# A state-space scan in chunks of 64 tokens instead of 128, on eight cores

## The diff under test

The scan works on half blocks of 64 tokens. The two halves of a block lie on partitions 0 to 63 and 64 to 127, so that decays, C times B and their product have 64 columns for each head, and one bank holds two groups where it held one. Sums of decays begin anew every 64 tokens. There are seven states after the first in place of three, in five buffers. `carried` and `within` work for each half: their matmuls have 64 columns in place of 128, and there are twice as many; those of `within` read 64 partitions in place of 128, and are made in two turns, the first ahead of `carried`. `states` reads 64 partitions, and is done for seven halves. x of two blocks is held. The order SCAN is another one, which is shown here in its first lines only.

```diff
@@ SCAN @@
-    ("own rows", (0, 0)), ("hold", (0, 0)), ("E", (0, 0)), ("ffn", 0), ("scale c", (0, 0)), ("downs", 0),
-    ("own rows", (0, 1)), ("weigh", 0), ("rows c", (0, 0)), ("diff", 0), ("rows c", (0, 1)), ("weigh", 1),
-    ("diff", 1), ("diff", 2), ("hold", (0, 1)), ("G", (0, 0)), ("diff", 3), ("weigh", 2), ("G", (0, 1)),
-    ("load out", 0), ("pair", 0), ("E", (0, 1)), ("diff", 4), ("weigh", 3), ("bt", 0), ("load z", 0), ("diff", 5),
...
+    ("own rows", (0, 0)), ("E", (0, 0)), ("bt", 0), ("downs", 0), ("ffn", 0), ("E", (0, 1)), ("diff", 0),
+    ("weigh", 0), ("G", 0), ("diff", 1), ("st", 0), ("weigh", 1), ("xt", (1, 0)), ("own rows", (0, 1)),
+    ("xt", (1, 1)), ("E", (1, 0)), ("hold", (0, 0)), ("hold", (0, 1)), ("pair", 0), ("scale c", (0, 0)),
+    ("steps", (1, 0)), ("xt", (1, 2)), ("rows c", (0, 0)), ("bt", 1), ("weigh", 2), ("xt", (1, 3)),
...
@@ -210,8 +206,10 @@
     for what, p in SCAN:
         out += {"pair": [("y", 2 * p), ("y", 2 * p + 1)] if what == "pair" else [], "gram z": [("gram", WZ)],
                 "spread z": [("spread", WZ)]}.get(what, [])
-        if what in ("bt", "st", "ot"):
+        if what in ("bt", "ot"):
             out.append((what, p))
+        if what == "st":
+            out += [("st", p, e) for e in range(2 - (p == Q - 1))]
     out += [("wo", g, k) for g in range(G) for k in range(2)]
     return out, few_from, few_to
 
...
@@ -362,6 +362,8 @@
         hl = [carve(TT // 2).bitcast(F16) for _ in range(2)] + [early(TT // 2).bitcast(F16) for _ in range(2)]
         high = at[0]
         scan_diag = arena[:, high - P:high]
+        sc.append(arena[:, high - P - G * HP:high - P].rearrange("p (g w) -> p g w", g=G))
+        assert high - P - G * HP >= top + 4 * TT
 
         xld_flat = [arena[:, low_hin + 2 * TT:high], arena[:, ARENA - Q * D:ARENA]]
         xld = [f.rearrange("p (q d) -> p q d", q=Q) for f in xld_flat]
...
@@ -399,11 +401,11 @@
         crep = carve(G * P).rearrange("p (g i) -> p g i", g=G)
         at[0] = top
         more = [late[:, o:o + TT] for o in range(more_at, more_at + 4 * TT, TT)]
-        lb = [carve(4 * P) for _ in range(2)] + more[0:2]
-        mb = [carve(4 * P) for _ in range(2)] + more[2:4]
+        lb = [carve(4 * P) for _ in range(2)]
+        mb = [carve(4 * P) for _ in range(2)]
         at[0] = high
         bp = carve(G * 4 * S).rearrange("p (g h s) -> p g h s", g=G, h=4)
-        xd = carve(DS)
+        xd = [[carve(TT) for _ in range(4)], more]
 
         n_x, n_down = KC * NCONV * P, NF * D
         raw_z_flat = gu_h[:, :].bitcast(F32)[:, 0:KC * DS]
...
@@ -446,6 +448,7 @@
         assert len(sz) >= NX + 2 and 2 * TT == Q * D
         total = free[-1][:, 2 * TT:4 * TT].rearrange("p (q d) -> p q d", q=Q)
         sz = sz[:NX]
+        sc.append(sz[NX - 1].rearrange("p (g w) -> p g w", g=G))
 
         bank = [ctx.enter_context(nc.psum_tensor(f"bank{i}", [P, TT], F32)) for i in range(8)]
         acc_bank, a_bank, d_bank = bank[0:2], bank[2:5], bank[5:8]
...
@@ -831,29 +838,30 @@
                     e = mm(eo[:, span(r)], head_of[:, r, :], cumb[b][:, span(q)], start=True, stop=True)
                 e.then_inc(a_full.sem, 1)
 
-            def c_times_b(q, b):
-                if q == 0:
-                    pe.wait_ge(s_ffn.sem, s_ffn.at(b))
+            def c_times_b(q):
+                if q < 2:
+                    pe.wait_ge(s_ffn.sem, s_ffn.at(q))
                 else:
-                    pe.wait_ge(s_m.sem, s_m.at(G * (q - 1) + 4 * b + 3))
-                pe.wait_ge(s_cm.sem, s_cm.at((q, b)))
-                for r in range(4):
-                    c = mm(acc_bank[b][:, span(r)], xbc[:, NX + b, span(q)], cm[:, 4 * b + r, :], start=True, stop=True)
+                    pe.wait_ge(s_m.sem, s_m.at(GH * (q - 2) + GH - 1))
+                for b in range(2):
+                    pe.wait_ge(s_cm.sem, s_cm.at((q, b)))
+                    for e in range(2):
+                        half = slice(q * P + e * HALF, q * P + (e + 1) * HALF)
+                        c = mm(acc_bank[q % 2][HALF * e:HALF * (e + 1), b * 4 * HALF:(b + 1) * 4 * HALF], xbc[:, NX + b, half],
+                               cm[:, 4 * b:4 * b + 4, e * HALF:(e + 1) * HALF], start=True, stop=True, skip_group_check=True)
                 c.then_inc(s_g.sem, 1)
 
-            def diff(s):
-
-                q, g = divmod(s, G)
-                part, r = divmod(g, 4)
-                b = a_slot(("diff", s))[:, :].rearrange("p (h e i) -> p h e i", h=4, e=2)
-                if r == 0:
-                    pe.wait_ge(s_held.sem, s_held.at((q, part)))
-                rows = held_rows[part].rearrange("p h (e i) -> p h e i", e=2)
-                on_diagonal, above, below = [laid[:, r, k, :] for k in range(3)]
-                for e, w in enumerate([[on_diagonal, below], [above, on_diagonal]]):
-                    for to in range(2):
-                        last = mm(b[HALF * to:HALF * (to + 1), :, e, :], w[to], rows[:, :, e, :], start=True, stop=True,
-                                  skip_group_check=True)
+            def diff(p):
+
+                q, gg = divmod(p, GH)
+                b = a_slot(("diff", p))[:, :].rearrange("p (k h i) -> p k h i", k=2, h=4)
+                if gg % 2 == 0:
+                    pe.wait_ge(s_held.sem, s_held.at((q, gg // 2)))
+                rows = held_rows[gg // 2].rearrange("p h (e i) -> p h e i", e=2)
+                for k in range(2):
+                    for e in range(2):
+                        last = mm(b[HALF * e:HALF * (e + 1), k, :, :], laid[:, 2 * gg % 4 + k, :], rows[:, :, e, :], start=True,
+                                  stop=True, skip_group_check=True)
                 last.then_inc(a_full.sem, 1)
 
             def x_tokens(q, r):
...
@@ -873,52 +881,61 @@
 
             def states(q):
 
-                b = d_slot(("st", q))
+                halves = range(2 - (q == Q - 1))
+                banks = [d_slot(("st", q, e)) for e in halves]
                 pe.wait_ge(d_done.sem, d_done.at(("bt", q)))
                 if q:
                     pe.wait_ge(s_xs.sem, s_xs.at((q, 3)))
                 else:
                     pe.wait_ge(d_done.sem, d_done.at(("xt", q, 3)))
                 for g in range(G):
+                    x = xd[q % 2][g // 2]
                     for h in range(4):
-                        last = mm(b[S * h:S * (h + 1), g * HP:(g + 1) * HP], bp[:, g, h, :],
-                                  xd[:, (4 * g + h) * HP:(4 * g + h + 1) * HP], start=True, stop=True,
-                                  skip_group_check=True)
-                last.then_inc(d_full.sem, 1)
+                        w = (4 * (g % 2) + h) * HP
+                        for e in halves:
+                            rows = slice(HALF * e, HALF * (e + 1))
+                            last = mm(banks[e][S * h:S * (h + 1), g * HP:(g + 1) * HP], bp[rows, g, h, :], x[rows, w:w + HP],
+                                      start=True, stop=True, skip_group_check=True)
+                last.then_inc(d_full.sem, len(halves))
 
             def carried(s):
 
                 q, g = divmod(s, G)
-                banks = [d_slot(("y", s)), d_slot(("y", s + 1))]
+                banks = [d_bank[d_bank_of[("y", s + pr)]] for pr in range(2)]
                 if g % 4 == 0:
                     pe.wait_ge(s_cs.sem, s_cs.at((q, g // 4)))
+                    pe.wait_ge(d_done.sem, d_done.at(("st", q, 0)))
+                for k in range(2):
+                    for e in range(2):
+                        half = slice(k * P + e * HALF, k * P + (e + 1) * HALF)
+                        for h in (0, 2, 1, 3):
+                            rows = slice(S * h, S * (h + 1))
+                            o = HP * (h % 2)
+                            mm(banks[h // 2][o:o + HP, half], sc[(2 * q + e) % 5][rows, g + k, :],
+                               crep[rows, g + k, e * HALF:(e + 1) * HALF], start=False, stop=True, skip_group_check=True)
+
+            def within(s, turn):
+
+                q, g = divmod(s, G)
+                if turn:
+                    pe.wait_ge(s_turn, s // 2 + 1)
+                    banks = [d_bank[d_bank_of[("y", s + pr)]] for pr in range(2)]
+                else:
+                    banks = [d_slot(("y", s)), d_slot(("y", s + 1))]
+                    pe.wait_ge(s_m.sem, s_m.at(s // 2))
                     if q:
-                        pe.wait_ge(d_done.sem, d_done.at(("st", q - 1)))
-                    else:
-                        pe.wait_ge(s_carry, 1)
+                        pe.wait_ge(s_xs.sem, s_xs.at((q, g // 2)))
                 for k in range(2):
-                    for h in (0, 2, 1, 3):
-                        rows = slice(S * h, S * (h + 1))
-                        e = h % 2
-                        mm(banks[h // 2][HP * e:HP * (e + 1), span(k)], sc[q % 2][rows, g + k, :], crep[rows, g + k, :],
-                           start=k == 0, stop=False, skip_group_check=True)
-
```

(144 more changed lines are left out.)

10 lines of the change are left out of this document (3 added, 7 removed).

## What the kernel has to compute

```python
xn = _layernorm(x)
z, xBC, dt = split((xn @ W_in + b_in) * mup_vector)
x, B, C = split(silu(conv4(xBC) + conv_b))            # x: 32 heads x 64, B and C: 8 groups x 32
dt = softplus(dt + dt_bias)
a  = exp(dt * -exp(A_log))
state[t] = a[t] * state[t-1] + dt[t] * x[t] (outer) B[t]
y  = einsum(state, C) + D_param * x
y  = group_rmsnorm(y * silu(z)) * norm_w @ W_out + b_out
out = x_in + y + shared_expert(xn) + top2_of_8_experts(xn)
```

## Baseline

| | |
|---|---|
| time, median of 3 | 317.01 us (316.8 to 319.7) |
| the profiled execution | 319.18 us, span of its slowest core 317.4 us |
| spans of the cores | 313.1 to 317.4 us |
| mean granted clock | 0.950 to 0.977 of full speed |
| PE busy | 284.4 us, 90% of the span, 2427 matmul instructions |
| PE weight loads | 177.3 us, 56% |
| DVE, ACT, POOL busy | 219.1, 205.3, 152.9 us |
| chain that ended last | PE 73%, DVE 12%, DMA 5%, issue 4% |

### One profiled run, no edit

One profiled execution on the slowest core, in us unless ns is written; L12 is line 12 of the kernel. 1 busy time (PEld: TensorE's weight loads), 2 busy tenths in 40 slices (PEclk: granted clock), 3 DMA queues, 4 the chain that ended last, 5 costly groups with the idle time before them and its releaser, 6 DMA issues.

```text
span 317.4 us, 6389 instructions; the slowest of 8 cores (313.1 to 317.4 us)
## 1 busy us (share of the span) xinstructions
PE 284.4 (90%) x2427; PEld 177.3 (56%) x2427; DVE 219.1 (69%) x449; ACT 205.3 (65%) x389; POOL 152.9 (48%) x176
## 2 busy tenths in 40 slices
PE   0649799869779999999999999969999999999995
PEld 0535494436235565454444455748776776456884
DVE  3168839889987283657888553946999677975453
ACT  1244856467979977789797735846797699962000
POOL 3066640045672995595846458536555530630300
PEclk9999955999999999999999999979999999999999
DMA  7998800000000000001200018941110110000001
GB/s 203 306 337 272 268 0 2 0 0 4 0 0 3 2 0 2 0 3 66 60 0 0 0 49 220 310 125 35 36 35 2 35 37 0 2 0 2 0 0 66
DMA packets 8253, 19.68 MB, mean 62 GB/s; under 512 B 1040, under 2 KB 5792, under 8 KB 7328
## 3 DMA queue, kind: packets, MB, share of 16 engines
q1 hardware_dynamic: 8224, 19.29, 20.1%
HBM read 18.23 MB, written 1.05 MB: 61 GB/s over the span
## 4 chain that ended last, share of the span: by engine, by line
PE 73%; DVE 12%; DMA 5%; issue 4%; SPq 2%; ACT 2%; POOL 1%; DVEq 0%; ACTq 0%; POOLq 0%
PE bank L645 12%; PE bank L647 12%; PE bank L646 12%; PE bank L1053 9%; DMA wd_h<-w_gu 5%; PE bank L918 5%; PE bank L903 3%; PE bank L855 3%; PE bank L841 3%; PE bank L865 3%; PE bank L743 2%; PE bank L683 2%; DVE arena L1679 2%; DVE arena L1639 1%; PE bank L1036 1%
## 5 line engine op out<-in xcount | busy, mean ns | idle before, releaser
L1053 PE MATMUL bank<-gu_l,xbc 128*128 128x256 f32 x128 | 28.2, 380 | 0.0
L1392 POOL TENSOR_TENSOR arena<-arena 128x512 f32<-128x512 f32 x15 | 19.2, 1280 | 17.7 <-DVE arena L1639 17.0
L645 PE MATMUL bank<-xh,gu_h 128*128 128x512 f16 (+1 forms) x68 | 26.5, 390 | 0.3 <-DVE gu_l L1530 0.3
L646 PE MATMUL bank<-xl,gu_h 128*128 128x512 f16 (+1 forms) x68 | 26.5, 390 | 0.0
L647 PE MATMUL bank<-xh,gu_l 128*128 128x512 f16 (+1 forms) x68 | 26.5, 390 | 0.0
L1053 PEld LDWEIGHTS bank<-gu_l,xbc 128*128 128x128 f32 x128 | 24.2, 190 | 4.1 <-DVE wd_l L1869 0.8
L1838 DVE SCALAR_TENSOR_TENSOR xbc<-xbc,parm,bank 128x128 f32<-128x128 f32 x64 | 18.0, 342 | 10.4 <-PE bank L918 10.4
L697 PE MATMUL bank<-xbc 128*128 128x128 bf16 (+1 forms) x110 | 12.8, 291 | 13.5 <-DMA xbc<-w_x 10.7
L1113 ACT ACTIVATE late<-bank,late 128x512 f32<-128x512 f32 x23 | 17.9, 779 | 9.8 <-PE bank L647 5.6
L1244 ACT ACTIVATE arena<-bank,da 128x128 f32<-128x128 f32 x64 | 17.5, 388 | 9.5 <-PE bank L855 9.4
L1869 DVE SCALAR_TENSOR_TENSOR wd_l<-bank,gv,wd_l 128x256 f32<-128x256 f32 x32 | 14.0, 479 | 13.7 <-PE bank L1053 12.9
(11 more groups left out here) (283 smaller groups left out, 804.8 us busy)
## 6 DMA issues: line engine op xcount, KB each, us to landing
xbc<-w_x SPq DMA_DIRECT2D x4, 640.0 KB, 9.6
xbc<-w_down SPq DMA_DIRECT2D x1, 2176.0 KB, 10.5
arena<-c_rows SPq DMA_DIRECT2D x32, 64.0 KB, 2.1
gu_l<-w_out SPq DMA_DIRECT2D x1, 2048.0 KB, 12.4
gu_h<-w_z SPq DMA_DIRECT2D x1, 2048.0 KB, 19.4
xbc<-w_gu SPq DMA_DIRECT2D x1, 1152.0 KB, 22.5
arena<-x SPq DMA_DIRECT2D x2, 512.0 KB, 7.9
xbc<-w_gu SPq DMA_DIRECT2D x1, 1024.0 KB, 14.3
```

The lines of the kernel that those rows point to most:

```text
L645: mm(o, wh, rh, start=start, stop=False)
L646: mm(o, wh, rl, start=False, stop=False)
L1053: last = mm(b[:, j * D:(j + 1) * D], xbc[:, n, span(2 * k + j)], wo[:, n, :], start=n == 2 * g, stop=n == 2 * g + 1)
L1392: gp.tensor_tensor(a, a, third[n % RV], ALU.add).then_inc(s_added, 1)
```

## Measured

Run time went up by 1.5%.

The changed kernel took 323.36 us (322.25 to 325.24, 6 runs), against 318.52 us for the kernel before beside it: a ratio of 1.0148, with a 95% interval of 1.0106 to 1.0190. It is 4.8 us slower, where 311.5 us was forecast with a range up to 319.

The account below looks back on a forecast made before the run. The prediction took TensorE's work to bound the scan: `within` 3.5, C times B 5.2 and decays 4.5 us less, `states` 4.1 and `carried` 3.4 more, together 5.7 less, giving 311.5 us, range 304 to 319.

Parts of the forecast that it names:

- TensorE's work in the scan becomes less: Scan matmuls: fewer for C times B and decays, more but narrower for the rest; together 5.7 us less.
- the block's own part: `within` in the scan: 512 instructions of half the columns for 256, at about 25 ns; 12.8 us against 16.3, 3.5 less.
- the state's part: `carried` in the scan: at 25 ns per instruction too, 12.8 us against 9.4, 3.4 us more.
- C times B: Scan matmuls of C times B: 64 instructions, 8.7 us, become 32 of 256 columns, estimated 3.5 us; 5.2 less.
- the decays: Decay matmuls in the scan: 128 to 64 instructions of the same shape, 4.5 us less.
- the new states: `states` in the scan: 192 to 448 instructions at 16 ns each, 4.1 us more.
- The sum is one of TensorE's work: Scan: PE busy 10.00 of 10 us, chain almost without a wait, so only TensorE's work counts, in about 80 us.
- Slack for the order, not a term of its own: VectorE in the scan: products 10.9 us less, four more states give back 5.4; nothing taken for it.
- Stretches outside the scan stay as they are: Everything before and behind the scan: claimed unchanged, with no term in the sum.
- The rival that was named: Scan: narrow matmuls don't overlap, each costs 37 ns; 6.5 us slower, 323.5 us; chance 0.18 for slower by over 1%.

## Looking back

### Why the prediction was wrong

The forecast was 311.5 us, 304 to 319; measured were 323.36 us, 1.0148 times the kernel before. The main cause: TensorE ran out of instructions while the loads of w_out (2 MB, the weights of the last projection) and of the residual (0.5 MB) ran, and TensorE's granted clock fell after the idle time. With those two loads cut to a small part, and nothing else changed, the kernel fell from 1.0148 to 0.9984 times the one before, 5.2 us, as much as the whole loss of 4.8. That is about half of the way from the forecast, 0.983 times the time before, to the result; the other half is waits for the other engines and work ahead of the scan, told below.

- **TensorE's work in the scan becomes less: right, and by more than forecast.** Forecast 5.7 us less. The chain's pieces give, for the block's own part, 16 x (0.78 - 1.02) = 3.8 us less (forecast 3.5 less); for the state's part 16 x (0.62 - 0.59) = 0.5 more (forecast 3.4 more); for C times B 4 x 1.01 in place of 8 x 1.09, 4.7 less (forecast 5.2 less); for the decays 16 x 0.34 in place of 128 x 0.07, 3.5 less (forecast 4.5 less); for the new states, at 1.4 us for two halves and 1.03 for the last, about 5.2 in place of 3.1, 2.1 more (forecast 4.1 more). That is 9.4 less. The scan of the run with the two loads cut gives 7.7: 69.1 us without its gaps before, and 61.4 without gaps and half of the time at half clock there.

- **"The sum is one of TensorE's work": this is the step that failed.** It took the chain before, "almost without a wait", to hold for the chain after. In the median core gaps of TensorE in the scan rose from 1.2 to 8.1 us, and time at half clock from 0 to 12.0 us. The scan is 74.6 us long in place of 70.3: 4.3 more = 6.9 more of gaps, less 7.7 to 9.4 of work, and 5.1 to 6.8 that are left for the clock, where half of the 12.0 would be 6.0.

- **Where the gaps come from.** In the slowest core 6.2 of 9.1 us are waits for no semaphore, in the middle of loops of matmuls, one of 3.45 us. Counted in TensorE's instructions, these waits stand at fixed places 256 apart: of 94 that are over 0.4 us long, in all cores of all runs, every one comes when the count leaves 187 or 188 divided by 256, and none of 166 other waits does. So what is awaited is the next packet of instructions. The changed kernel has 682 more matmul instructions (3109 against 2427) and as many more weight loads, and the page counts 25 packets of instructions against 19. Beside a load a packet begins late more than it takes long: those that ended the longest stall of each core began 3.7 to 5.8 us after TensorE had entered the 256 instructions before theirs, where with the loads cut it was 0.4 to 2.0, and took 0.9 to 1.6 us themselves. The stall follows the load: with w_out loaded at 191 us instead of 230 the longest gap behind 235 us was 0.7 us at most in six of eight cores, where 1.8 to 3.7 had been, one of 3.1 to 5.0 us came at 202 to 205 us in every core, and the time stayed (1.0180 times before). More instructions make it worse: with the load of w_out put late in the kernel before, the packet beside it was as late, but landed 4.6 to 7.5 us before it was needed, no core fell to half clock, and the time was 0.9942 times before; with the matmuls of the kernel before cut in two, in the old order, every core stalled, seven of eight twice, and it took 1.0081 times before. The wide matmuls are no full protection: the kernel before itself stalls 0.5 to 2.7 us near 208 us in six of its eight cores, beside the loads of w_out and w_z together, and that is what the late load of w_out took away. The Trainium skill, "Advanced Engine Details and Errata", section ISA Cache, has instructions come in lines of 16 KB, 256 to a line. The trace agrees: 0.41 MB in 25 packets, stalls 256 instructions apart, and 1364 more matmuls and weight loads are 5.3 such lines, where 6 more packets were counted.

- **The clock.** Every stretch at half clock in the scan lies behind gaps or begins in one: 0.50 from 223 to 229 us behind a stretch of 5 us in which PE was busy for 2.72, and 0.50 from 244 to 250 us behind one of 9 us in which it was busy for 4.61. A pair of groups took 2.33 us there and 1.40 at full clock. The Trainium skill, "TensorE: Matmul & The Clock Gate", section HAM oscillation, has waits for data between groups of matmuls take the clock to its lower level again and again; by that rule, the trace agrees, with waits for instructions and for VectorE in the place of those for data. Not every gap did it: with the matmuls of the kernel before cut in two, six cores stalled for 2.8 to 3.4 us in all, and one of them fell to half clock.

- **"Slack for the order, not a term of its own": half wrong.** VectorE did become less busy, 217.3 us against 219.1. But there are waits for it: 2.9 us in the slowest core. All of them stand where TensorE takes a bank of PSUM that VectorE has yet to empty: ahead of `states`, which now fills two of the three banks it shares with the results where it filled one, and ahead of the first turn of `within`. With the loads cut, gaps were 5.8 us in the median core, nearly all of them waits for VectorE and GpSimd. To put VectorE's wait for GpSimd's root of the scale of w_z later shortened the gap it had been blamed for from 1.4 to 0.8 us, but made a new one of 1.1 to 3.3 us for ScalarE in seven of eight cores (1.0216 times before).

- **"Stretches outside the scan stay as they are": wrong by 1.5 us.** The scan began 1.9 us later (198.1 against 196.2), and what is behind it took 0.4 less (47.2 against 47.6). The sums of decays of the tokens before, near 73 us, have four more matmuls that keep the halves apart. The run of these sums took from 73.02 to 75.17 us before and from 73.38 to 76.88 after in core 0, 2.15 against 3.50 us, and ScalarE's operations of the median core stay 1.4 us late from there to the scan.

- **The rival that was named, 323.5 us, came near the number by another way.** It had narrow matmuls cost 37 ns each, as if they didn't overlap. They cost 19 ns (`carried`, 0.62 us for 32) and 24 ns (`within`, 0.78 for 32), so that way was closed, and that the number came near is chance; no rival spoke of how the instructions reach TensorE.

With the loads cut the sum closes: 1.4 us less in the scan (68.9 against 70.3), 0.6 less behind it, 1.8 more ahead of it, and a ratio of 0.9984, no difference. So even without stalls of instructions the gain of 7.7 us of work is spent, on waits for the other engines (4.6 us more of gaps), on 3.4 us at half clock, and on the sums of decays. Why the narrow kernel stalls more than the wide one with as many instructions (3.1 to 5.0 us beside the two loads together, against 1.2 to 2.2 and a second one of 0.3 to 1.4) stays open: it takes a pair of groups in 1.40 us against 1.70, but its order differs too.

### What to carry to other kernels

Cutting matmuls into more and narrower ones costs instructions, also where it saves array time: count them, and look which loads run beside the stretch where they are densest. A wait that the profile puts down to "issue", as it shows nothing that was awaited, in the middle of a loop without semaphores, near a load, is a sign that the engine ran dry, and it can be tested: count the engine's instructions up to each such wait, and see whether the counts differ by multiples of one packet, 256 here. In these runs moving the load moved the stall; it was smaller with less traffic beside it and with fewer instructions. Idle time can cost a second time, by half clock behind it: here 6.9 us of new gaps came with 12.0 us at half clock, which cost some 5 to 7 us more. And a matmul saved is no gain where the engine then waits for a bank that another has to empty: count the banks again when the pieces get smaller.

### What the runs showed of the hardware that had not been expected

Narrow fp32 matmuls that change their place in the array went at these rates, by the profile's count: 16 ns each for 128 rows, 32 columns of the array and 64 columns of data, 11 ns for the same with 64 rows (1.41 us for 128), 19 ns for 32 rows by 64 columns, and 24 ns for 64 rows by 64 columns, against 64 ns for 128 rows, 64 columns of the array and 128 columns of data. The same matmuls with 128 rows, cut from 128 to 64 columns of data, took 1.08 us for 32 where 16 had taken 1.02, 34 ns each. And loads held PE without a single semaphore between them, by making its instructions late: for 3.1 to 5.0 us beside two loads of 2 MB, and for 1.8 to 3.7 us at a time beside one.
